# A fused attention and mixture-of-experts kernel: Gelu(h) split before it is stored, the preamble of the expert phase reordered, expert weights loaded one block at a time

### What is the reference?

```python
o = attention(rms_norm(x) * (1 + scale) + shift)        # 16 heads
y = o + o @ W_out
h = y @ down_w + down_b                                  # 512 -> 256
topv, topi = top_k(softmax(y @ router_w + router_b - cost), 2); gate = softmax(topv)
out = sum_k gate_k * expert_{topi_k}(h)                  # expert: gelu(gelu(h) @ w1 + b1) @ w2 + b2
out = out + 0.1 * shared(h)                              # same form, width 256
out = out @ up_w + up_b + gelu(y) @ core_w + core_b
return x + out
```

### What does the change do?

In the first phase the transposed Gelu(h) is now split into hi (ScalarE) and lo (VectorE) in the buffer that also splits weights, and both are stored. The first quarter of it is loaded back during the last batch, into the place of the split x; the second by SyncE at the start of the second phase, the others by ScalarE's queue in the loop of the shared expert. VectorE's own splits of the second phase go. VectorE makes the row numbers for the padding first, then probabilities, then the tile numbers, all ahead of its loop; the gates follow at the second batch. SyncE reads four registers later. GpSimd begins its weight loads after the third batch's hidden products and waits for each load before it issues the next; w_up comes last.

```diff
+        def load_gh(eng, buf, q):
+            for s in range(2):
+                eng.dma_start(buf[:, s, :]..., ght_dram[:, q * QB:(q + 1) * QB, s, :]).then_inc(d_gh[q % 2], 16)
...
+                def store_ght(b):
+                    sp.wait_ge(v_ghT, b + 1)
+                    sp.dma_start(ght_dram[:, b, :, :], half_split[:].bitcast(F32)).then_inc(d_split, 16)
...
                     if b == NB - 1:
                         sp.wait_ge(e_qkv, 6 * NB)
-                        sp.wait_ge(d_split, 16 * (2 + 2 * (EARLY - 1)))
+                        sp.wait_ge(d_split, 16 * (NHALF + NB - 1))
+                        load_gh(sp, ght_early, 0)
...
-                    act.activation(ght, b_a[0][:], ACT.Copy).then_inc(a_ghT, 1)
+                    act.wait_ge(d_split, 16 * stored_before_ght(b))
+                    act.activation(half_split[:, 0, :], b_a[0][:], ACT.Copy).then_inc(a_ghT, 1)
...
                         dve.tensor_tensor(resid[...], resid[...], b_s[t][:], ALU.add).then_inc(v_core, 1)
+                        if t == 0:
+                            dve.wait_ge(a_ghT, b + 1)
+                            dve.tensor_tensor(half_split[:, 1, :], b_a[0][:], half_split[:, 0, :].bitcast(F32),
+                                              ALU.subtract).then_inc(v_ghT, 1)
...
             def _(sp):
-                load_gh(0)
-                load_gh(1)
-                load_gh(2)
-                load_gh(3)
-                sp.dma_start(corr_rhs[E:2 * E, :], a["e_b2"]).then_inc(d_corr, 16)
-                sp.dma_start(corr_rhs[2 * E:KX, :], a["s_b2"].unsqueeze(0)).then_inc(d_corr, 16)
+                load_gh(sp, ght_buf[1], 1)
                 sp.wait_ge(d_slots, 16 * 2 * NT)
...
                 first_tiles(sp, first, E)
-                image_row = [sp.value_load(route_i[0:1, 2, e:e + 1], ...) for e in range(0, E, 2)]
+                sp.dma_start(corr_rhs[E:2 * E, :], a["e_b2"]).then_inc(d_corr, 16)
+                sp.dma_start(corr_rhs[2 * E:KX, :], a["s_b2"].unsqueeze(0)).then_inc(d_corr, 16)
...
                 sp.dma_start(x_slots[:], rows(slots_dram, 0)).then_inc(d_xs, 16)
+                sp.wait_ge(v_image, 1)
+                image_row = [sp.value_load(route_i[0:1, 2, e:e + 1], ...) for e in range(0, E, 2)]
...
                 scatter(pool, NB - 1)
-                load_blocks(pool, EARLY, RING)
-                pool.dma_start(w_up_t[:].bitcast(F32), split_dram[:, NHALF - LC:NHALF, :, :]).then_inc(d_up, 16)
+                def load_in_turn(k0, k1):
+                    for k in range(k0, k1):
+                        load_blocks(pool, k, k + 1)
+                        in_order = ...
+                        n = sum(expert_of(j) == expert_of(k) for j in in_order[:in_order.index(k) + 1])
+                        pool.wait_ge(d_we[expert_of(k)], 16 * n)
+                pool.wait_ge(e_h, 3 * HB)
+                load_in_turn(EARLY, EARLY + 4)
                 pool.wait_ge(e_y, Y0)
-                load_blocks(pool, EARLY - 1, EARLY)
+                load_in_turn(EARLY - 1, EARLY)
+                load_in_turn(EARLY + 4, RING)
                 for e in range(1, E):
...
-                        load_blocks(pool, k0, k1)
+                        load_in_turn(k0, k1)
+                pool.dma_start(w_up_t[:].bitcast(F32), split_dram[:, NHALF - LC:NHALF, :, :]).then_inc(d_up, 16)
...
             def _(act):
+                    if u in (QB - 1, 2 * QB - 1):
+                        load_gh(act, ght_buf[u // QB], u // QB + 2)
...
             def _(dve):
-                probabilities()
                 dve.wait_ge(e_count, 1)
                 dve.tensor_copy(counts[:], count_bank[:, 0:E]).then_inc(v_count, 1)
                 dve.wait_ge(v_count, 1)
-                gates()
-                split_gh(0)
-                split_gh(1)
+                step(dve.tensor_tensor(row_f[:, 0, :], region0[:], counts[:], ALU.add))
+                dve.tensor_copy(route_i[:, 1, 0:E], row_f[:, 0, :]).then_inc(v_rows, 1)
+                probabilities()
...
+                tiles()
                 first = []
                 for u in range(NB):
...
-                    if u == 0:
-                        tiles()
-                    if u in (1, 3):
-                        split_gh(u // 2 + 2)
+                    if u == 1:
+                        gates()
...
             def shared_hidden(u):
-                        pe.wait_ge(v_glo, q + 1)
+                        pe.wait_ge(d_gh[q % 2], 32 * (q // 2 + 1))
```

More of the change, by code:

```diff
@@ L69, in adaln_moe_program @@
     y_dram = nc.dram_tensor("y_scratch", [(MAXT + 1) * ST, L], F32).ap()
-    ght_dram = nc.dram_tensor("ght_scratch", [P, NB, LC * SEQ], F32).ap()
+    ght_dram = nc.dram_tensor("ght_scratch", [P, NB, 2, LC * SEQ], F32).ap()
     NHALF = 2 * (NEB + 2)
@@ L114, in adaln_moe_program @@
         MISC = 2
+        QB = 2
+        xt_or_ght = sbt("xt_or_ght", [P, 2 * KC * SEQ], F32R)
+        d_gh = [sem("d_gh0"), sem("d_gh1")]
+        def load_gh(eng, buf, q):
+            for s in range(2):
+                eng.dma_start(buf[:, s, :].rearrange("p (b n) -> p b n", b=QB).bitcast(F32),
+                              ght_dram[:, q * QB:(q + 1) * QB, s, :]).then_inc(d_gh[q % 2], 16)
+        ght_early = xt_or_ght[:].rearrange("p (s n) -> p s n", s=2)
         def load_slot(eng, ring_slot, k, done):
@@ L176, in adaln_moe_program @@
             xs = sb("xs", [P, KC * SEQ])
-            xt = pair("xt", [P, KC, SEQ])
+            xt = [xt_or_ght[:, i * KC * SEQ:(i + 1) * KC * SEQ].rearrange("p (c s) -> p c s", c=KC) for i in range(2)]
             qkraw = sb("qkraw", [P, 4, D])
@@ L192, in adaln_moe_program @@
             idxf = sb("idxf", [P, TB, 8])
-            ght = sq[:, 1, :]
             rowmax = sb("rowmax", [P, 2, TB, HG])
@@ L239, in adaln_moe_program @@
             d_w = [sem("d_w0"), sem("d_w1")]
-            d_ght = sem("d_ght")
             p_const = sem("p_const")
@@ L258, in adaln_moe_program @@
             d_yzero = sem("d_yzero")
-            e_core, v_core, e_ghT, a_ghT = sem("e_core"), sem("v_core"), sem("e_ghT"), sem("a_ghT")
+            e_core, v_core, e_ghT, a_ghT, v_ghT = sem("e_core"), sem("v_core"), sem("e_ghT"), sem("a_ghT"), sem("v_ghT")
             d_half, a_half, v_half, d_split = [sem("d_half0"), sem("d_half1")], sem("a_half"), sem("v_half"), sem("d_split")
@@ L274, in adaln_moe_program, with stored_before_half, stored_before_ght @@
             assert len(half_at) == NHALF
+            def stored_before_half(u):
+                return u + next(b for (b, s), n in half_at.items() if n == u)
+            def stored_before_ght(b):
+                return b + sum(len(steps) for steps in HALF_STEPS[:b + 1])
             parts = []
@@ L378, in _ @@
                             load_half(half_at[b, s] + 2)
[L379 to L382, removed]
+                    store_ght(b)
+                sp.wait_ge(d_split, 16 * (NHALF + NB))
                 sp.wait_ge(d_yzero, 16)
@@ L430, in _ @@
                             pool.wait_ge(v_ss, 4 * b + n - 1)
-                        if n == 1 and b >= 2:
-                            pool.wait_ge(d_ght, 16 * (b - 1))
                         pool.tensor_tensor(sq[:, n % 2, :], qkraw[:, n, :], qkraw[:, n, :], ALU.mult).then_inc(p_sq, 1)
@@ L519, in half_hi @@
                     if u >= 1:
-                        act.wait_ge(d_split, 16 * u)
+                        act.wait_ge(d_split, 16 * stored_before_half(u))
                     act.activation(half_split[:, 0, :], half_src[:, u % 2, :], ACT.Copy).then_inc(a_half, 1)
@@ L594, in _ @@
                     act.wait_ge(e_ghT, b + 1)
-                    if b >= 1:
-                        act.wait_ge(d_ght, 16 * b)
-                    act.activation(ght, b_a[0][:], ACT.Copy).then_inc(a_ghT, 1)
+                    act.wait_ge(d_split, 16 * stored_before_ght(b))
+                    act.activation(half_split[:, 0, :], b_a[0][:], ACT.Copy).then_inc(a_ghT, 1)
             @block.vector
@@ L627, in split_x @@
                     dve.wait_ge(a_xaff, KC * (b + 1))
-                    hi, lo = (w[:].rearrange("p c s -> p (c s)") for w in xt)
+                    hi, lo = (w.rearrange("p c s -> p (c s)") for w in xt)
                     dve.tensor_copy(hi, xs[:]).then_inc(v_xT, 1)
@@ L901, in scores_T @@
                         if b >= 1:
-                            pe.wait_ge(a_ghT, b)
+                            pe.wait_ge(v_ghT, b)
                         pe.wait_ge(a_xaff, KC * min(b + 2, NB))
@@ L1049, in pair @@
                 return sb(name + "_hi", shape, F32R), sb(name + "_lo", shape, F32R)
-            QB = 2
             acc = sb("acc", [P, NT, L])
@@ L1057, in ring_slot @@
                 return ring_early[:, r] if r < EARLY else ring_late[:, r - EARLY]
-            ghT_f = sb("ghT_f", [P, 2, QB * LC * SEQ])
-            ghT = pair("ghT", [P, 2, QB * LC * SEQ])
+            ght_late = sb("ght_late", [P, 2, QB * LC * SEQ], F32R)
```

(36 more changed lines are left out.)

### What does the profiler show before the change?

The page is one execution under the profiler, slowest core; times in us unless marked ns, Lnnn a source line. Parts: engine busy times, 40 slices in busy tenths (PEclk is TensorE's granted clock), DMA queues, the critical chain, the costliest instruction groups (busy, mean ns, idle before and its releaser), DMA issues. The chain is left out here.

```text
span 855.6 us, 14896 instructions
## 1 busy us (share of the span) xinstructions
PE 765.8 (89%) x5393; PEld 691.0 (81%) x5393; DVE 562.0 (66%) x1309; ACT 410.0 (48%) x740; POOL 166.6 (19%) x165
## 2 busy tenths in 40 slices
PE   7669999999899999999999998986779989999697
PEld 7448898888888888888988987875669879999464
DVE  3777758858857866866876875747535435545487
ACT  3584465465365465565465464443434434444111
POOL 0404003033122122132121220014000100000374
PEclk9979999999999999999999998997979989999799
DMA  7449103413312312322321326107925732111154
GB/s 276 171 155 355 50 13 111 142 46 111 111 62 105 121 73 87 111 99 86 113 99 62 117 94 234 75 25 259 381 86 210 267 113 64 50 48 49 55 185 166
DMA packets 49421, 107.75 MB, mean 126 GB/s; under 512 B 5433, under 2 KB 25290, under 8 KB 46546
## 3 DMA queue, kind: packets, MB, share of 16 engines
q1 hardware_dynamic: 38266, 76.28, 25.4%
q0 software_dynamic: 5376, 25.17, 8.0%
q10 hardware_dynamic: 5720, 5.51, 1.9%
HBM read 59.23 MB, written 47.71 MB: 125 GB/s over the span
## 5 line engine op out<-in xcount | busy, mean ns | idle before, releaser
L926 PE MATMUL ps_pv<-v_rows,att 128*128 128x96 f32 x1024 | 134.9, 277 | 8.8 <-ACT att L515 8.2
L926 PEld LDWEIGHTS ps_pv<-v_rows,att 128*128 128x128 f32 x1024 | 126.8, 194 | 13.0 <-ACT att L515 7.4
L697 DVE TENSOR_REDUCE rowmax<-ps_s 128x2 f32<-128x512 f32 x128 | 87.9, 688 | 35.6 <-PE ps_s L881 35.4
L515 ACT ACTIVATE att<-ps_a 128x512 f32<-128x512 f32 x128 | 75.2, 593 | 55.8 <-PE ps_a L906 55.7
L814 PE MATMUL ps_mm<-early,xt_hi 128*128 128x512 f32 x180 | 82.0, 456 | 16.3 <-DVE xt_lo L631 12.2
L433 POOL TENSOR_TENSOR sq<-qkraw 128x512 f32<-128x512 f32 x32 | 35.0, 1095 | 270.9 <-ACT qkraw L493 270.7
L1292 DVE CAST hid_hi<-hid_f 128x256 fp32r<-128x256 f32 x118 | 34.5, 293 | 67.7 <-ACT hid_f L1221 66.5
L816 PE MATMUL ps_mm<-early,xt_lo 128*128 128x512 f32 x180 | 72.1, 401 | 0.0
L815 PE MATMUL ps_mm<-early,xt_hi 128*128 128x512 f32 x180 | 72.0, 400 | 0.0
L157 POOL DMA_INDIRECT slots_scratch<-gh_tok,slot_idx x32 | 42.1, 1316 | 150.3 <-DVE slot_idx L149 143.0
L906 PE MATMUL ps_a<-stacks 100*128 100x256 f32 x256 | 58.7, 311 | 1.5 <-DVE stacks L758 1.1
(11 more groups left out here) (298 smaller groups left out, 2032.2 us busy)
## 6 DMA issues: line engine op xcount, KB each, us to landing
split_scratch<-half_split SPq DMA_DIRECT2D x44, 512.0 KB, 2.9
half_src<-in_e_w SPq DMA_DIRECT2D x40, 256.0 KB, 3.2
ring_late<-split_scratch POOLq DMA_DIRECT2D x8, 1024.0 KB, 12.2
early<-split_scratch POOLq DMA_DIRECT2D x7, 1024.0 KB, 5.5
y_scratch<-gh_tok SPq DMA_DIRECT2D x1, 6400.0 KB, 22.3
early<-split_scratch SPq DMA_DIRECT2D x6, 1024.0 KB, 11.6
y_scratch<-y_slots ACTq DMA_DIRECT2D x21, 256.0 KB, 2.2
gh_tok<-slots_scratch SPq DMA_DIRECT2D x21, 256.0 KB, 2.6
```

Of the source, the lines that this page charges most:

```text
L515: act.activation(att[:, h % 4, :], b_a[h % 2][:], ACT.Exp).then_inc(a_exp, 1)
L697: dve.tensor_reduce(rowmax[:, (h // HG) % 2, :, h % HG], b_s[h % 2][:].rearrange("p (t k) -> p t k", t=TB), AX.X, ALU.max).then_inc(v_max, 1)
L926: mm = pe.matmul(b_pv[:, o:o + PVW], att[:, h % 4, k * SEQ + t * P:k * SEQ + (t + 1) * P], v_rows[:, k, h * VW:h * VW + PVW], start=k == 0 ...
```

### How long did it take before?

| | us |
|---|---|
| median of 3 runs (lowest to highest) | 864.15 (857.6 to 867.06) |
| the profiled execution: its time | 857.51 |
| its span | 855.6 |
| TensorE matmul, busy | 765.8 (89%) |
| VectorE, busy | 562.0 (66%) |
| ScalarE, busy | 410.0 (48%) |

### What happened to the run time?

The edit saved 1.2% of the run time.

The changed kernel takes 853.89 us (median of 4 runs, 849.55 to 855.08) beside 862.41 us for the kernel before on the same chip: a ratio of 0.9884, 95% interval 0.9837 to 0.9931. That is 8.5 us, under half of the 19 us of the forecast, and just inside its range. Medians here are of all executions of a kernel; ratios and intervals leave out executions more than 1.5% above its fastest one. The profiled execution took 853.15 us, with a span of 851.0 us.

The account below looks back on a forecast made before the run. The prediction took the second phase, from about 580 us, as bound by TensorE with three holes. Its terms, 4 + 8 + 3 + 5 - 2, gave 18 to 19 us gained, so 845 us, range 836 to 854.

Parts of the forecast that it names:

- The first hole: TensorE's 7.5 us wait before the shared expert's first matmul mostly goes; shared expert ends some 4 us earlier.
- The hole ahead of the first tile: TensorE's empty 616 to 623 us, before the first expert tile, goes: about 8 us.
- the claim that the tile is there first: First expert tile is loaded near 608 us, before the shared expert is done at about 611 us.
- The clock behind that hole: Slow clock after TensorE's empty 616 to 623 us cost 4 us, of which 3 come back.
- 3 us back less 2 us lost: 3 us regained from the slow clock; 2 us lost as ring loads run into the first expert's short tiles.
- The second tile wait: TensorE's longer tile wait, behind queued ring loads, is halved with single loads: 4 us, plus 1 us of clock.
- the forecast's rival: Weight loads through the expert loop delay five short tiles by 4 us each: 864 us; within 1% had chance 0.10.

### Why the prediction held in its direction and missed in its size

**Main cause.** The gain comes from the weight loads, which now start later and go one at a time. Before, GpSimd issued 7 MB at once at the start of the second phase, and SyncE's padding of the experts' regions and the first expert tile came behind them: the padding took 14.2 us to issue and the first tile was transposed 42.6 us into the phase, now 9.4 us and 34.0 us. With the loads queued as before, and all the rest of the change kept, the kernel took 863.35 us, the same as before (ratio 1.001, interval 0.9982 to 1.0039). With the loads in turn alone, on the kernel before, the ratio was 0.9949 (0.9903 to 0.9995) and the tile came at 37.3 us. So the gain needs the loads in turn; what they give alone is known only as something up to 1%, though in the one trace of that kernel the second phase was as short (265.3 us) as with the whole change (265.6 us). The other 3.3 us at the first tile come with the split Gelu(h) and count only where the loads are in turn. The order of VectorE's preamble is no part of it: put back, the kernel took 851.27 us (ratio 0.987).

**The first hole: 4 us predicted, 4.3 us measured.** The forecast took TensorE's 7.5 us in front of the shared expert as filled, but let ScalarE's table for Gelu bound the first Gelu at 5.5 us into the phase; it ran at 5.1 us, so that 3.3 us of the hole stayed as a wait behind the first products, and the shared expert ended 30.8 us into the phase instead of 35.1 us. The split that now stands in the first phase cost little there: 65.9 us for an undisturbed batch in both kernels, and 0.6 us at the end of the last batch.

**The hole ahead of the first tile: 8 us predicted, 4.2 us measured.** The forecast had the padding begin when the last scatter lands, 10.5 us into the phase, and the tile loaded before the shared expert is done. The padding began at 13.2 us, because the scatter took 6.1 us to land among a quarter of Gelu(h) that ScalarE had loaded at the same moment (3.6 us with that load moved away), and between the last padding issue and the tile's issue SyncE spent another 7.9 us, 6.5 us of it reading its eight tile numbers. TensorE's wait fell from 7.9 us to 3.6 us and did not vanish. The step that failed is the claim that the tile is there first: even with no weights moving at all SyncE's chain left a wait of 3.8 us.

**The clock behind that hole: 3 us predicted, about 0.6 us measured.** After 3.3 us in which TensorE stood empty the granted clock was 0.59 in the next 5.7 us and 0.82 in the 6 us after (before, after 8 us: 0.50 in 5 us and 0.75 in 6 us). By these figures the slow stretch cost an estimated 3.4 us instead of 4.0 us: a smaller hole left nearly the same loss, and the step that failed is that most of it goes with the hole. Besides, TensorE waits 0.5 and 1.6 us for tiles that are loaded beside the weights while the first expert runs; from the first tile to the fifth expert it is 0.6 us longer, where the forecast had 3 us back less 2 us lost.

**The second tile wait: 5 us predicted, 1.5 us measured.** Two steps failed. The longest wait in the list of waits, 7.9 us, was taken for one deep in the expert loop, but it is the first tile's own, already counted; the other one was 5.4 us, in the fifth expert's last tile, for the first tile of the sixth. It did shrink, to 1.1 us, but the stretch around the fifth expert fell only from 21.2 us to 19.7 us, because loads one at a time do not leave the DMA free: they keep it at a share of 0.80 through that whole stretch, where queued loads had 0.54, and the stores of outputs then take 4.1 to 5.8 us. With the weight loads that run there held back until the fifth expert is done, and all else as changed, the stretch fell to 15.0 us and the kernel took 849.22 us. That this collision takes gain away was the forecast's rival; it was too large at 4 us for each of five tiles, as the collision cost 4.7 us in the fifth expert's whole stretch, and the way there was 0.6 us longer than before. (With the loads in turn alone, on the kernel before, that stretch took 15.9 us at a DMA share of 0.82, so the share by itself does not set the cost.)

**The sum.** 4.3 + 4.2 for the two holes (8.6 us at the first tile's transpose), 0.6 us lost in the first tiles and 1.5 us won at the fifth expert make 9.5 us between the two traces' second phases, and the medians differ by 8.5 us. These parts are from one execution of each kernel. The Trainium skill (DMA: Bandwidth & Descriptors, "Issuing engines are not separate DMA queues") says that transfers started by ScalarE, SyncE or GpSimd run on the same 16 DMA engines and interleave. The traces agree: with the weights held until the first tile the DMA share from the padding to the tile was 0.59 at 192 GB/s, and with them in turn it was 1.00 at 363 GB/s in the last 9 us of the shared expert, which is fed from other engines' queues and ended 2.8 us later.

Not settled: how much of the 3.3 us is the split's and how much comes from the other places and times of its loads; the split was not tried without the new places of its loads. Also open is how much the loads in turn give alone, within its interval.

### What carries over to other kernels?

Issue a weight load when its slot is about to be needed, not when it is free: transfers that the next step waits for share the DMA with it, whichever engine issues them. One load at a time shortens the queue but lengthens the traffic, so keep it out of stretches whose tiles are shorter than a load, here 4.4 us for a tile of one block beside loads that land after 5.2 to 5.6 us (medians). And before two waits of a list are priced, put each on the timeline, or one hole is counted twice.

### What was not expected of the hardware?

- A store of 256 KB landed in 2.1 us with no weight load under way, and in 4.1 to 5.8 us in the same stretch beside single loads of 1 MB; beside such loads earlier in the expert loop it was 2.2 to 4.5 us.
- Behind a pause of 3.3 us the granted clock was 0.59 in 5.7 us and 0.82 in 6 us, not much better than behind a pause of 8 us (0.50 in 5 us, 0.75 in 6 us).
- The first phase of unchanged code varies: the second phase began at 580.5 us in the trace of the kernel before and at 587.8 us in that of the kernel with only the weight loads changed, which act later. A batch at a granted clock of 1.00 took as little as 65.9 us, one with a dip 68.0 to 68.6 us.
